# Two slots for the transposed K, one read of the attended heads, and a new order of the last tiles in a gated cross-attention block

## The edit

KA gets two slots, and the wait of its transpose for KBD's transfers moves back by one tile. oT is read back in one transfer over all 128 partitions in place of four of 32, with its rows in another order, and Wo's rows are laid out to match on the host. R has eight slots instead of seven. In SyncE's loop send_o stands first, load_r and store last. `blk` and `cq` have two slots; the last three tiles' FP4 chains use b_Y and b_K in turn. The steps of the last seven or so tiles are put in another order on every engine; those of SyncE, TensorE and the end of VectorE's are shown, GpSimd's and ScalarE's are left out. Counts of `warm` matmuls there change too.

```diff
-    RING = 7
+    RING = 8
...
-        QA, KA = sb("QA", [P, D]), sb("KA", [P, D])
+        QA, KA = sb("QA", [P, D]), sb("KA", [P, 2, D])
...
-        blk = sb("blk", [P, 8, NB])
-        cq = sb("cq", [P, D])
+        blk = sb("blk", [P, 2, 8, NB])
+        cq = sb("cq", [P, 2, D])
...
+        def bank_Y(t):
+            return b_K if t in (LAST - 2, LAST) else b_Y
+
+        def apart(t):
+            return t >= LAST - 2
+
...
                     sp.wait_ge(kbd_zero, 1)
                 for j in range(NQ):
                     q = slice(QD * j, QD * j + QD)
-                    sp.dma_start(KBD[q, j, :], KA[q, :]).then_inc(kbd_in, 16)
+                    sp.dma_start(KBD[q, j, :], KA[q, t % 2, :]).then_inc(kbd_in, 16)
 
             def send_o(t):
                 sp.wait_ge(oS_ok, t + 1)
                 if valid(t - 1):
-                    sp.wait_ge(o_in, 64 * t)
+                    sp.wait_ge(o_in, 16 * t)
                 sp.dma_start(o_dram, oS[:, :]).then_inc(o_out, 16)
 
             def fetch_o(t):
                 sp.wait_ge(o_out, 16 * (t + 1))
                 if valid(t - 1):
                     sp.wait_ge(oT_lo, t)
-                for m in range(NQ):
-                    sp.dma_start(oT[QD * m:QD * m + QD, :].rearrange("p (j e) -> p j e", j=NQ),
-                                 o_dram.rearrange("(j d) (m e) -> m d j e", j=NQ, m=NQ)[m]).then_inc(o_in, 16)
+                sp.dma_start(oT[:, :].rearrange("p (j e) -> p j e", j=NQ),
+                             o_dram.rearrange("(j d) (m e) -> (d m) j e", j=NQ, m=NQ)).then_inc(o_in, 16)
 
             def store(t):
                 sp.wait_ge(out_ok, t + 1)
...
             fetch_v(1)
             spread_P(1)
             load_x(5)
-            send_o(1)
+            load_r(4)
             for i in range(2, LAST - 3):
+                send_o(i - 1)
                 send_v(i)
-                load_r(i + 2)
                 load_c(i + 3)
-                if i >= 4:
-                    store(i - 4)
                 fetch_o(i - 1)
                 fetch_v(i)
                 spread_K(i + 1)
                 spread_P(i)
                 load_x(i + 4)
-                send_o(i)
+                load_r(i + 3)
+                if i >= 4:
+                    store(i - 4)
+            send_o(LAST - 4)
             send_v(LAST - 3)
-            load_r(LAST - 1)
             load_c(LAST)
-            store(LAST - 7)
             fetch_o(LAST - 4)
             fetch_v(LAST - 3)
             spread_K(LAST - 2)
-            spread_P(LAST - 3)
-            send_o(LAST - 3)
             send_v(LAST - 2)
             load_r(LAST)
-            store(LAST - 6)
-            fetch_o(LAST - 3)
+            spread_P(LAST - 3)
             fetch_v(LAST - 2)
+            store(LAST - 7)
+            send_o(LAST - 3)
+            send_v(LAST - 1)
             spread_K(LAST - 1)
             spread_P(LAST - 2)
+            fetch_o(LAST - 3)
             send_o(LAST - 2)
-            send_v(LAST - 1)
+            fetch_o(LAST - 2)
+            spread_K(LAST)
+            fetch_v(LAST - 1)
+            spread_P(LAST - 1)
+            send_v(LAST)
+            fetch_v(LAST)
+            send_o(LAST - 1)
+            store(LAST - 6)
+            fetch_o(LAST - 1)
+            spread_P(LAST)
             store(LAST - 5)
-            fetch_o(LAST - 2)
-            fetch_v(LAST - 1)
-            spread_K(LAST)
-            spread_P(LAST - 1)
-            send_o(LAST - 1)
-            send_v(LAST)
-            fetch_o(LAST - 1)
-            fetch_v(LAST)
-            spread_P(LAST)
             store(LAST - 4)
             store(LAST - 3)
             store(LAST - 2)
...
-                pool.tensor_tensor(tokens(KA[:, :]), tokens(KA[:, :]), per_token(bkA[:, :]), ALU.add).then_inc(Kb_ok, 1)
+                pool.tensor_tensor(tokens(KA[:, t % 2, :]), tokens(KA[:, t % 2, :]), per_token(bkA[:, :]), ALU.add).then_inc(Kb_ok, 1)
...
-                    return blk[:, k, :]
+                    return blk[:, t % 2, k, :]
...
-                if valid(t - 1):
-                    pool.wait_ge(xdq_ok, t)
+                if valid(t - 2):
+                    pool.wait_ge(xdq_ok, t - 1)
...
-                act.wait_ge(o_in, 64 * (t + 1))
+                act.wait_ge(o_in, 16 * (t + 1))
...
                 act.wait_ge(ln2_r, 8 * t + 8)
-                if valid(t - 1):
+                if t == 0:
+                    act.wait_ge(wlow_ok, 2)
+                elif apart(t):
+                    act.wait_ge(xdq_ok, t - 1)
+                    act.wait_ge(KA_ok, NT)
+                else:
                     act.wait_ge(xdq_ok, t)
-                else:
-                    act.wait_ge(wlow_ok, 2)
-                act.activation(b_Y[:, :], R[:, t % RING, :], ACT.Identity, bias=w[:, s, 11:12],
+                act.activation(bank_Y(t)[:, :], R[:, t % RING, :], ACT.Identity, bias=w[:, s, 11:12],
                                scale=w[:, s, 12:13]).then_inc(xh2_ok, 1)
 
             def steps_of_y(t):
                 act.wait_ge(y_ok, t + 1)
                 if valid(t - 1):
-                    act.wait_ge(r_ok, t)
-                act.activation(cq[:, :], b_Y[:, :], ACT.Abs, scale=A4).then_inc(cq_ok, 1)
+                    act.wait_ge(r_ok, t - 1 if apart(t) else t)
+                act.activation(cq[:, t % 2, :], bank_Y(t)[:, :], ACT.Abs, scale=A4).then_inc(cq_ok, 1)
 
             def clamp_low(t):
                 act.wait_ge(r_ok, t + 1)
-                act.activation(b_Y[:, :], b_Y[:, :], ACT.Relu, bias=F4_MAX).then_inc(low_ok, 1)
+                act.activation(bank_Y(t)[:, :], bank_Y(t)[:, :], ACT.Relu, bias=F4_MAX).then_inc(low_ok, 1)
 
             def clamp_high(t):
                 act.wait_ge(low_ok, t + 1)
-                act.activation(b_Y[:, :], b_Y[:, :], ACT.Relu, bias=2 * F4_MAX, scale=-1.0).then_inc(cl_ok, 1)
+                act.activation(bank_Y(t)[:, :], bank_Y(t)[:, :], ACT.Relu, bias=2 * F4_MAX, scale=-1.0).then_inc(cl_ok, 1)
 
             def spread_last_P():
...
-                if valid(t - 1):
-                    dve.wait_ge(kbd_in, 64 * t)
-                dve.transpose(by_token(KA[:, :]), heads(b_K[:, :])).then_inc(KA_ok, 1)
+                if valid(t - 2):
+                    dve.wait_ge(kbd_in, 64 * (t - 1))
+                dve.transpose(by_token(KA[:, t % 2, :]), heads(b_K[:, :])).then_inc(KA_ok, 1)
...
-                dve.transpose(heads(oS[:, :]), by_token(b_PV[:, :])).then_inc(oN_ok, 1)
+                dve.transpose(oS[:, :].rearrange("p (k d m) -> p k m d", k=KC, m=NQ),
+                              b_PV[:, :].rearrange("p (v k m) -> p k m v", k=KC, m=NQ)).then_inc(oN_ok, 1)
...
-                dve.reciprocal(blk[:, 7, :], blk[:, 6, :]).then_inc(inv_ok, 1)
+                dve.reciprocal(blk[:, t % 2, 7, :], blk[:, t % 2, 6, :]).then_inc(inv_ok, 1)
-                dve.tensor_tensor(blocks(b_Y[:, :]), blocks(b_Y[:, :]), per_block(blk[:, 7, :]), ALU.mult).then_inc(y_ok, 1)
+                dve.tensor_tensor(blocks(bank_Y(t)[:, :]), blocks(bank_Y(t)[:, :]), per_block(blk[:, t % 2, 7, :]), ALU.mult).then_inc(y_ok, 1)
-                dve.scalar_tensor_tensor(out=b_Y[:, :], in0=cq[:, :], scalar=B4, in1=b_Y[:, :],
+                dve.scalar_tensor_tensor(out=bank_Y(t)[:, :], in0=cq[:, t % 2, :], scalar=B4, in1=bank_Y(t)[:, :],
-                dve.scalar_tensor_tensor(out=b_Y[:, :], in0=cq[:, :], scalar=B4, in1=b_Y[:, :],
+                dve.scalar_tensor_tensor(out=bank_Y(t)[:, :], in0=cq[:, t % 2, :], scalar=B4, in1=bank_Y(t)[:, :],
...
             subtract_steps(LAST - 3)
-            attended(LAST - 2)
-            ln2_stats(LAST - 2)
-            ln2_mean(LAST - 2)
-            ln2_var(LAST - 2)
-            scores_max(LAST)
-            less_max(LAST)
-            dequantise(LAST - 3)
-            output(LAST - 4)
-            block_max(LAST - 2)
-            exp_sum(LAST)
-            over_sum(LAST)
+            attended(LAST - 1)
             over_scale(LAST - 2)
+            last_heads_T()
             scaled(LAST - 2)
-            P_T(LAST)
-            add_steps(LAST - 2)
-            subtract_steps(LAST - 2)
-            dequantise(LAST - 2)
-            attended(LAST - 1)
             ln2_stats(LAST - 1)
+            last_low_o()
             ln2_mean(LAST - 1)
             ln2_var(LAST - 1)
-            output(LAST - 3)
-            last_heads_T()
+            add_steps(LAST - 2)
+            dequantise(LAST - 3)
+            subtract_steps(LAST - 2)
+            attended(LAST)
             block_max(LAST - 1)
-            last_low_o()
-            over_scale(LAST - 1)
-            scaled(LAST - 1)
-            attended(LAST)
-            add_steps(LAST - 1)
-            subtract_steps(LAST - 1)
             ln2_stats(LAST)
             ln2_mean(LAST)
             ln2_var(LAST)
+            dequantise(LAST - 2)
+            over_scale(LAST - 1)
+            scaled(LAST - 1)
+            output(LAST - 3)
+            block_max(LAST)
```

(225 more changed lines are left out.)

## The program it belongs to

```python
Q = (layernorm(x) @ Wq.T + bq).reshape(bs, sl, 16, 32)
K = (ctx @ Wk.T + bk).reshape(bs, sl, 16, 32)
V = (ctx @ Wv.T + bv).reshape(bs, sl, 16, 32)
weight = softmax(einsum('bshd,bsgd->bshg', Q, K))
attn = einsum('bshg,bsgd->bshd', weight, V).reshape(bs, sl, 512)
x = x + tanh(g_xattn[0]) * (attn @ Wo.T + bo)
# feed-forward: layernorm(x) and its weight are rounded to FP4 (E2M1) in blocks of 16,
# with block scales rounded to FP8 (e4m3)
out = (xq * xs) @ (wq * ws).T * output_scale + bias
x = x + tanh(g_ffn[0]) * out
```

## Where the time went without the edit

| | before |
|---|---|
| time, median of 2 runs, us | 539.03 |
| profiled execution, its own time, us | 538.8 |
| its span, us | 537.0 |
| TensorE busy, share of the span | 93% |
| VectorE, ScalarE, GpSimd busy | 79%, 64%, 72% |
| TensorE busy in 60 to 460 us | 387.1 of 400 us |
| TensorE busy in 460 to 537 us | 59.4 of 77 us |
| granted TensorE clock, 60 to 460 us | 1.00 |
| send_o (L219) issues in the loop at | 242.5 to 272.9 us, three of them: one in 15.2 us |
| issue to landing, median, 200 to 400 us | o_scratch 2.0, oT 3.2 (each of four), PBD 2.0, KBD 2.4 us |

### Its profile

The page is one execution under the profiler, slowest core; times in us unless marked ns, Lnnn a source line. Parts: engine busy times, 40 slices in busy tenths (PEclk is TensorE's granted clock), DMA queues, the critical chain, the costliest instruction groups (busy, mean ns, idle before and its releaser), DMA issues.

```text
span 537.0 us, 11602 instructions
## 1 busy us (share of the span) xinstructions
PE 499.2 (93%) x3931; PEld 365.3 (68%) x3962; DVE 423.0 (79%) x755; ACT 342.6 (64%) x859; POOL 387.3 (72%) x431
## 2 busy tenths in 40 slices
PE   6899999999998999999999999999999999996775
PEld 2677766777766777777777777777777777774442
DVE  1799987778787778888788788888888888886663
ACT  3567876666666666667776666666677766655442
POOL 7887787877657778877777778877777777755530
PEclk9999999999999999999999999999999999998997
DMA  7776656566667666676667666667777666544301
GB/s 269 253 213 173 173 155 177 153 161 181 172 173 190 173 161 156 165 187 174 189 184 188 173 172 160 177 167 191 185 188 187 184 191 181 143 120 118 85 33 40
DMA packets 126347, 90.19 MB, mean 168 GB/s; under 512 B 76112, under 2 KB 91984, under 8 KB 126288
## 3 DMA queue, kind: packets, MB, share of 16 engines
q1 hardware_dynamic: 125760, 89.32, 61.1%
q10 hardware_dynamic: 528, 0.13, 0.1%
HBM read 47.73 MB, written 24.90 MB: 135 GB/s over the span
## 4 chain that ended last, share of the span: by engine, by line
PE 43%; SPq 27%; DMA 13%; POOL 5%; ACT 5%; issue 4%; DVE 3%; ACTq 0%; POOLq 0%
PE bank L1247 10%; PE bank L1248 10%; PE bank L1249 10%; SPq L213 9%; SPq L226 7%; DMA PBD<-PT 6%; PE bank L1323 6%; SPq L203 5%; DMA o_scratch<-oS 3%; PE bank L1356 3%; PE bank L1310 2%; DMA oT<-o_scratch 2%; ACT oS L572 2%; DMA wraw<-in_L_xattn_Wq 2%; SPq L172 1%
## 5 line engine op out<-in xcount | busy, mean ns | idle before, releaser
L372 POOL TENSOR_TENSOR probs<-probs,srec 128x512 f32<-128x512 f32 x32 | 33.6, 1050 | 78.0 <-DVE srec L879 78.0
L612 ACT ACTIVATE bank<-bank 128x512 f32<-128x512 f32 x32 | 18.6, 582 | 83.0 <-DVE bank L957 83.0
L854 DVE STREAM_TRANSPOSE KA<-bank 128x512 f32<-128x512 f32 x32 | 34.6, 1082 | 40.0 <-DMA KBD<-KA 38.0
L1247 PE MATMUL bank<-WTh_o,oTh 128*128 128x512 f32 x128 | 51.7, 404 | 6.1 <-POOL oTl L406 5.4
L1247 PE MATMUL bank<-WTh_q,xTh 128*128 128x512 f32 x128 | 53.9, 421 | 0.2 <-DVE WTl_q L813 0.2
L1247 PE MATMUL bank<-WTh_v,cTh 128*128 128x512 f32 x128 | 53.0, 414 | 0.1
L1247 PE MATMUL bank<-WTh_k,cTh 128*128 128x512 f32 x128 | 51.0, 398 | 1.2 <-DVE KA L854 1.2
L1248 PE MATMUL bank<-WTl_k,cTh 128*128 128x512 f32 x128 | 50.6, 396 | 0.0
L1249 PE MATMUL bank<-WTh_q,xTl 128*128 128x512 f32 x128 | 50.6, 395 | 0.0
L1248 PE MATMUL bank<-WTl_q,xTh 128*128 128x512 f32 x128 | 50.6, 395 | 0.0
L1249 PE MATMUL bank<-WTh_v,cTl 128*128 128x512 f32 x128 | 50.6, 395 | 0.0
(11 more groups left out here) (140 smaller groups left out, 1357.9 us busy)
## 6 DMA issues: line engine op xcount, KB each, us to landing
cin<-in_ctx SPq DMA_DIRECT2D x32, 256.0 KB, 3.5
xin<-in_x_T SPq DMA_DIRECT2D x32, 256.0 KB, 2.9
R<-in_x SPq DMA_DIRECT2D x32, 256.0 KB, 3.1
KBD<-KA SPq DMA_DIRECT2D x128, 64.0 KB, 2.3
v_scratch<-vN SPq DMA_DIRECT2D x32, 256.0 KB, 2.5
VV<-v_scratch SPq DMA_DIRECT2D x32, 256.0 KB, 4.2
out<-R SPq DMA_DIRECT2D x32, 256.0 KB, 3.6
PBD<-PT SPq DMA_DIRECT2D x126, 64.0 KB, 2.0
```

Of the source, the lines that this page charges most:

```text
L1247: pe.matmul(bank[:, :], h_, WTh[i][:, k, :], start=(k == 0), stop=False)
```

## Measured

Change in run time: -3.3%.

The kernel after takes 520.68 us (median of 9 runs, 519.97 to 521.53) against 538.82 us for the kernel before, run beside it (8 runs, 535.95 to 541.72): a ratio of 0.9667, 95% interval 0.9644 to 0.9691. It is faster by 18 us, inside the range of 516 to 534.

What follows compares the result with a forecast made beforehand. The prediction saw two close limits in the loop, SyncE's queue round (15.2 us) and TensorE (14.7 us), with TensorE alone setting the pace afterwards. Loop and tail gains gave 539 - 8 - 6 = 525 us, range 516 to 534.

Steps and rivals of the forecast that it cites:

- What bounds the loop before and after: Loop: SyncE's queue round, 15.2 us before, falls to about 13.8 us, under TensorE's 14.7, so TensorE alone sets the pace.
- One issue of fetch_o in place of four takes 1.1 us off the round: SyncE's loop: fetch_o's four issues cost 1.6 us a round; one in their place leaves about 0.5 us.
- Moving load_r and store behind load_x gains almost nothing: SyncE's loop: 1.1 us a round leaves the chain, but fetch_o's wait for o_scratch gives most of 0.9 us back.
- KA in two slots costs and brings nothing by itself: VectorE in the loop: its wait for KBD goes, which costs nothing by itself, but transposes become punctual.
- 8 us for the loop: Loop, 60 to 460 us: 8 us off, with TensorE waiting 6.1 us for PBD and 2.6 us for oTl.
- About 5 us in the last tiles: Tail: attend ahead of project_Q and the preceding project_o fills the 9 us gap until heads return; about 5 us.
- About 2 us at the very end: After the last project_o: new order and second bank remove two VectorE steps (0.61, 0.71 us) and some waits; about 2 us.
- the forecast of 6: Tail: 6 us taken off in all, since chains of the last three tiles still run in latency.
- The strongest way to the other side: Last seven tiles: engines hold each other up, oT's read lands late; tail loses 6 us, loop gains 4: 541 us.

## Afterwards

### Why the prediction was right, and where it was not

The main cause: in the kernel before, a round of SyncE's queue (send_o, the transfers behind it, PBD's landing, attend, keep_o) took 15.0 to 16.5 us for most of the first 303 us and set the pace, while TensorE's work for a tile takes 14.62 us. The change brought the queue's round under TensorE's. The loop's part of the change alone took 528.5 us against 539.1 us, and the other 8 us of the 18 come from the last tiles. The prediction had this mechanism, and 525 us against 520.7 measured; what two of the loop's three edits would give it had wrong, and its number for the loop owes nothing to those terms. Its steps:

- *What bounds the loop before and after.* Right: SyncE's queue before, TensorE after; after the change every round of tiles 3 to 26 takes 14.62 us. It took the queue to bind all along at 15.2 us; in fact it bound until 303 us, and the rounds then ran at 14.62 us in the old kernel too.
- *One issue of fetch_o in place of four takes 1.1 us off the round.* The issues did shrink, from 1.93 to 0.38 us. But with this edit alone the kernel took 535.6 us and the round fell by 0.34 us: of the 1.41 us by which KBD's first issue came earlier, KBD's own issues took 0.94 us back, 4.64 instead of 3.70 us. The same rows still stood ahead of them; that the rows are the reason is argued from the runs of the next step.
- *Moving load_r and store behind load_x gains almost nothing (0.2 us a round), as fetch_o then waits for o_scratch.* This step failed, and it was the largest part: this edit alone, with R's eight slots, took 530.1 us. The wait came as forecast, 0.66 us a round. What the step left out is that 256 rows less stand in the queue ahead of KBD and PBD, and their issues got through 1.6 us earlier. With two transfers of 512 bytes and 128 rows each in the old place the gain was gone (538.7 us, ratio to the kernel before 0.9979), and with the same two of one row each nearly all of it was there (530.9 us, ratio 0.9869). So the rows ahead of KBD, and the packets that they bring, made the difference, and not the bytes; two issues more cost next to nothing here. The rows act in two ways. The stretch from send_o to the end of PBD's issues is 1.04 us longer with 128 rows than with one. Of this 0.49 us came ahead of KBD's first issue, where the one-row transfers issue in 0.30 us instead of 0.45 us and mostly while fetch_o would wait anyway; 0.55 us came behind it, where KBD's and PBD's issues stalled longer. The step also took the wrong line for the store: L186 is send_v, the store is L231 with 3.9%, so the two that move were 7.7% or 1.2 us a round and not 1.1. The Trainium skill, in "DMA: Bandwidth & Descriptors", section "Why small descriptors are slow (HBM only)", says of transfers with HBM that the bus inside the DMA engines has a fixed overhead per packet and that each operation carries a fixed amount of descriptor metadata. The runs agree that something is paid by the row: with 128 rows of four bytes in place of 128 rows of 2 KB the mean round of tiles 1 to 26 was 14.98 us against 15.03. Whether it is this overhead they do not show.
- *KA in two slots costs and brings nothing by itself.* Right: 537.9 us, ratio 0.9979 (0.9941 to 1.0016), though 24 us of VectorE's waiting went.
- *8 us for the loop.* 10.6 us measured. The 8 us were read from TensorE's waits for PBD and oTl, 6.1 and 2.6 us, and not from the queue's terms, of which one was too large and one too small; so they came near all the same. TensorE's 14.62 us cut off whatever the queue gained beyond it: the three edits gave 3.5, 1.3 and 9.1 us each alone by their medians, and 10.6 together.
- *About 5 us in the last tiles, from setting attend of a tile ahead of the preceding output projection, which fills the 9 us in which the heads travel.* Right by the traces, though no run has this order alone: from send_o of tile 26 to send_o of tile 30 it is 59.6 us before and 55.1 us after, 4.5 us less. From attend of tile 29 to its output projection it is 11.4 us before (476.8 to 488.2) and 11.5 us after (462.9 to 474.4). Before, TensorE stood idle for 4.2 us of it, up to 487.3 us, and its projection matmuls then started 0.42 us apart at a granted clock of 0.50 (488 to 489 us). After, the projections of Q and of the preceding tile's output fill it, the longest idle time is 0.9 us, and the matmuls start 0.23 us apart. The kernel before:

```profile
487.33 1.49 PE L1356 MATMUL bank<-WfT,xdT 128*128 128x512 bf16 x3 [4.21 <-ACT xdT L629]
```

And the kernel after:

```profile
474.37 0.47 PE L1323 MATMUL bank<-WTh_o,oTh 128*128 128x512 f32 x1 [0.90 <-POOL oTl L411]
```

- *About 2 us at the very end, from VectorE's order and the second bank.* The time came, 1.9 us, but not from there: this step's reason failed. From the last residual (attended) to the start of the last dequantise it is 13.3 us before (515.0 to 528.3) and 13.9 us after (497.9 to 511.8): no gain at all. The gain lies behind it, from there to the end of the span 8.7 against 6.2 us (22.0 and 20.1 us together). Before, the transposes of the last tile stood behind nine warm matmuls, which ran at half the clock after TensorE had been idle for 4.9 us. The kernel before, TensorE's timeline:

```profile
525.72 1.89 PE L1356 MATMUL bank<-WfT,xdT 128*128 128x512 bf16 x4 [4.91 <-ACT xdT L629]
527.39 4.05 PE L1257 MATMUL bank<-maskB,maskA 128*128 128x512 bf16 x9
531.23 0.60 PE L1241 MATMUL bank<-ident,xdq 128*128 128x128 bf16 x4
```

The last dequantise was over at 529.0 us, so the transposes were 2.2 us late. The kernel after, the same place:

```profile
510.09 1.04 PE L1432 MATMUL bank<-WfT,xdT 128*128 128x512 bf16 x4 [0.26 <-ACT xdT L646]
510.97 1.24 PE L1333 MATMUL bank<-maskB,maskA 128*128 128x512 bf16 x5
512.57 0.40 PE L1317 MATMUL bank<-ident,xdq 128*128 128x128 bf16 x4 [0.36 <-DVE xdq L996]
```

  Here five warm matmuls take 1.24 us at the full clock and end ahead of xdq. With the old last tiles and two warm matmuls for nine the same stretch was 2.0 us shorter in the trace; the time of the whole kernel, 528.3 against 528.5 us, could not show it. "TensorE: Matmul & The Clock Gate" of the Trainium skill, section "What's actually happening", says that the throttled clock is TensorE's default and that activity releases it; the trace agrees: the granted clock is 0.50 from 525 to 530 us, which is the 1.2 GHz level, after the idle 4.9 us, and 1.00 in the same stretch of the kernel after, where the longest idle time is 1.1 us.
- *A term that was missing.* Between attend of the last tile and its output projection 6.4 us (505.6 to 512.0) became 4.5 us (490.5 to 494.9): the last heads go through VectorE's transpose into oS, then through TensorE's. Before, VectorE's started 3.4 us behind attend (508.98), after a residual of an earlier tile (L936) that waited for the feed-forward on TensorE, and TensorE's stood behind that feed-forward and the transposes of an earlier tile. After, VectorE's starts 1.2 us behind attend (491.60), and TensorE's directly follows it, at 492.76. This is most of the 2.3 us by which the tail, with 8.3 us (4.5 + 1.9 + 1.9), beat the forecast of 6.

The strongest way to the other side, that the written-out order would make one engine hold up another, showed only in part: two rounds of the last tiles take 15.5 and 16.1 us, and the next 9.3 us makes up for them. The single read of oT did not land late either: 3.6 us after its issue, against 3.1 us for each of four whose issues alone took 1.93 us.

What stays open: why the old kernel's queue fell to 14.62 us by itself at about 303 us. Up to there it took 11.6 to 13.3 us from send_o to the end of PBD's issues, and in the loop's rounds behind it 10.7 to 11.5 us; what changed the traces do not say. The kernels with one edit of the loop each did the same near that tile, and so did the one with the one-row transfers; the one with two 128-row transfers did not. Open is also how much of the tail the second bank bears.

### What to carry to other kernels

When one queue issues all transfers, count the rows, and with them the packets, that stand ahead of the urgent ones, before the issues and the bytes: put loads and stores that nobody waits for behind the transfer on the critical path, in the time when the queue would wait anyway. Price a shortened issue by the stall of the next one, which may swallow it. In a drain, keep TensorE's filler matmuls short enough to end before their successor's data is there, and count them at the low clock if an idle stretch stands ahead.

### What the runs showed of the hardware

- A transfer of 512 bytes in 128 rows took 3.5 us from issue to landing and 0.45 us to issue; in the same run one of 256 KB in 128 rows (R<-in_x), elsewhere in the queue, took 3.3 us and 0.44 us. With one row the issue took 0.30 us.
- One transfer of 128 partitions in place of four of 32 with the same rows: 0.38 against 1.93 us of issue, but 4.2 against 3.1 us to landing when it stands behind load_r and store, and 3.6 us in the kernel after.
- Four issues of 64 KB each into KBD or PBD take 2.43 us for PBD in most rounds, and 4.64 us on average for KBD where oT's single read stood right ahead.
- Warm matmuls of 512 columns start 0.22 us apart at the granted clock of 1.00 and 0.43 us apart at 0.50.
